# Causal mask of the recurrent layers' attention: a TensorE matmul into the scores of the keys instead of GpSimd fills of the exponentials

## The chip, the cores and the metric

The kernel runs on one core of one Trainium2 chip. The metric is device microseconds from the start to the end of one execution, as the median of several runs; lower is better.

## What is computed

The network has eight blocks with residual connections over x of shape 2 x 256 x 512 (512 tokens). Two of them, the first and the fifth, are the recurrent layers that the change touches. Each reads three 128-wide inputs out of a 512-wide hidden state, runs causal attention with 16 heads of width 8, writes the result back through a gated state update, and then does the same once more with a small gated layer in place of attention. The others (a quantized feed-forward layer, two cross attentions over 512 context tokens, two mixtures of experts, one fake-quantized feed-forward layer) are not touched. The attention of a recurrent layer:

```python
q = rope(q, pos)
k = rope(k, pos)
scores = jnp.einsum('bqhd,bkhd->bhqk', q, k) / np.sqrt(HD).astype(np.float32)
mask = jnp.tril(jnp.ones((l, l), dtype=bool))
scores = jnp.where(mask, scores, jnp.float32(-1e+30))
p = jax.nn.softmax(scores, axis=-1)
o = jnp.einsum('bhqk,bkhd->bqhd', p, v)
```

with b = 2, l = 256, NH = 16, HD = 8.

## The kernel before

All weights and activations sit in SBUF in float32 or float32r. The engines run five instruction streams written out by hand, one function for each stage and engine, and they meet only through semaphores. A Signal such as p_ok counts completions; `p_ok(k, n)` is the value after n completions in layer k. Each engine works its own stream strictly in the order written. There is no planner, and the order around the change is that of the loops below.

In a recurrent layer k (0 or 1) the 16 heads of a batch are taken in NG = 4 groups of GH = 4 heads, so B * NG = 8 groups i in all. The four heads of a group lie in the four bands of 32 partitions. A head needs only 25 rows there: three float32r parts of 8 rows and one more row that carries the negated row maximum. In the profile these matmuls have 25 rows of weights.

Attention runs in two sweeps over the groups:

- First sweep, queries on the partitions. `scores(i)` (lines 617 to 637) starts each bank with the causal matrix, as a matmul of the identity (weights, 128 x 128) with the causal matrix (moving, twice 128 columns; line 624), and adds the scores of four heads (lines 630 and 635). VectorE takes the row maxima (line 1667). They go into the query's extra row, which is transposed again (line 612) and copied to `qT`.
- Second sweep, keys on the partitions. `scores_of_keys(j)` (lines 662 to 674) makes the transposed scores minus the maximum, for two heads of a group at a time: j = 2i and 2i + 1, 16 values of j in a layer. For the first tile of 128 keys it has 256 query columns per head, for the second 128. No mask is in them. The matmul is line 671. ScalarE takes the exponential of 128 x 768 values (line 1255) and counts p_ok. GpSimd then sets to zero what lies above the diagonal, two `affine_select` instructions of 128 x 256 for each j (line 2143), and counts pm_ok. `values(i)` (line 648) multiplies the exponentials of four heads with the values, in four bands of 32 columns. ScalarE copies the result out (`output`), `outputs(i)` transposes it (line 658), and VectorE divides by the sum (lines 1698 and 1701).

TensorE's order in the second sweep is what sets the pace (lines 713 to 735):

```python
for i in range(B * NG):
    ...
    for j in (2 * i + 2, 2 * i + 3):
        if j < 2 * B * NG:
            scores_of_keys(j)
    if i == B * NG - 1:
        pe.wait_ge(*yT_ok(k, 1))
        products(k, 0, 0, 0)
        biases(k, 0, 0).then_inc(w1_ok.sem, 1)
    values(i)
    if i:
        outputs(i - 1)
    if i == NG:
        turn_out(0)
```

`products` is line 759, `biases` line 752, `turn_out` line 680. `scores_of_keys(j)` waits for the exponential of j - 2, since the scores of j use the same PSUM banks. `values(i)` waits for GpSimd's pm_ok of both halves of group i. While the second sweep runs, VectorE also splits a mask into parts in layer 0 (`mask_parts`, lines 1677 to 1680), between its divisions. After the second sweep, ScalarE and VectorE turn the products of line 759 into the state update, and GpSimd takes part in it (`rat_write`).

The causal matrix is `v("causal")`, 128 x 128 float32r, 0 where the column is at most the row and -1e30 elsewhere.

Of the kernel before, what the change touches and what calls it, by code (L numbers as in the profile page):

```python
# [13 lines left out]
ALU = mybir.AluOpType  # L14
# [7 lines left out]
P = 128  # L22
B, S, D = 2, 256, 512
# [22 lines left out]
NG = NH // GH  # L46
# [171 lines left out]
def program(nc, a, out):  # L218


    with ExitStack() as ctx:
        buf = sbuf_map(nc, (nc.sbuf_base + 31) // 32 * 32)
        ps = ctx.enter_context(nc.psum_tensor("ps", [P, 8, 512], F32))

        def v(name):
            return buf[name]

        def signal(name, per):
            return Signal(ctx.enter_context(nc.semaphore(name)), per)

        x, xn, xnT = v("x"), v("xn"), v("xnT")
        identr = v("identr")
# [60 lines left out]
        max_ok = signal("max_ok", B * NG)  # L293
        sk_ok = signal("sk_ok", 2 * B * NG)
        p_ok = signal("p_ok", 2 * B * NG)
        pm_ok = signal("pm_ok", 2 * B * NG)
        o_ok = signal("o_ok", B * NG)
        oT_ok = signal("oT_ok", B * NG)
        ot_ok = signal("ot_ok", B * NG)
# [207 lines left out]
        def _(pe):  # L507
# [81 lines left out]
            def rat_attention(k):  # L589
# [25 lines left out]
                kT, qT = v("kT%d" % k), v("qT%d" % k)  # L615
# [22 lines left out]

                def values(i):
                    b, g = i // NG, i % NG  # L640
                    pe.wait_ge(*pm_ok(k, 2 * i + 2))
                    if i >= 1:
                        pe.wait_ge(*oT_ok(k, i))
                    for kt in range(QT):
                        for r in range(GH):
                            n = S - kt * P
                            pt = v("p%d%d" % (k, i % 2))[:, r, kt * S:kt * S + n]
                            mm = pe.matmul(ps[SLOT * r:SLOT * r + SLOT, 4, kt * P:S],
                                           v("vs%d" % k)[:, b * QT + kt, g * GH + r, :], pt,
                                           start=(kt == 0), stop=True, skip_group_check=True)  # L650
                    mm.then_inc(o_ok.sem, 1)
# [10 lines left out]
                def scores_of_keys(j):  # L662
                    i, half = j // 2, j % 2
                    b, g = i // NG, i % NG
                    if j >= 2:
                        pe.wait_ge(*p_ok(k, j - 1))
                    for kt in range(QT):
                        for r in (2 * half, 2 * half + 1):
                            row = slice(SLOT * r, SLOT * r + 3 * HD + 1)
                            n = S - kt * P  # L670
                            mm = pe.matmul(ps[:, r, kt * S:kt * S + n],
                                           kT[row, g, b * S + kt * P:b * S + (kt + 1) * P],
                                           qT[row, g, b * S + kt * P:(b + 1) * S], start=True, stop=True)
                    mm.then_inc(sk_ok.sem, 1)

                def turn_out(b):
# [34 lines left out]
                turn(0, 1, 6)  # L711
                pe.wait_ge(*sT_ok(k, 5))
                scores_of_keys(0)
                scores_of_keys(1)
                for i in range(B * NG):
                    if i == 1:
                        pe.wait_ge(*sT_ok(k, 6))
# [12 lines that stand above are left out]
# [1372 lines left out]
        def _(pool):  # L2102
            def step(ins):
                link(pool, "pool", ins)
# [6 lines left out]
            def norm(n):  # L2111

                if n == 0:
                    pool.wait_ge(*mv_ok(n, NT))
                    inverse_root(0, NT).then_inc(rstd_ok.sem, NT)
                    return
                for t in range(NT):
                    pool.wait_ge(*mv_ok(n, t + 1))
                    inverse_root(t, t + 1).then_inc(rstd_ok.sem, 1)

            def rat_read(k, half, nout):
                for t in range(NT):
                    pool.wait_ge(*ymv_ok(2 * k + half, t + 1))
                    inverse_root(t * nout, (t + 1) * nout).then_inc(yrstd_ok.sem, 1)

            def rat_pads(k):
                qks, vs_ = v("qks%d" % k), v("vs%d" % k)
                if k:
                    pool.wait_ge(*x_ok(2, 1))
                    pool.wait_ge(*hw_ok(0, 1))  # L2130
                    pool.memset(qks[:, :, :, :, :], 0.0)
                    step(pool.memset(vs_[:, :, :, :], 0.0))
                pool.memset(qks[:, :, 1, :, 3 * HD:3 * HD + 1], -1.0)
                pool.memset(vs_[:, :, :, HD:HD + 1], 1.0).then_inc(pads.sem, 1)

            def rat_attention(k):
                for j in range(2 * B * NG):
                    half = 2 * (j % 2)
                    pool.wait_ge(*p_ok(k, j + 1))

                    for c in (0, 2 * P):
                        m = v("p%d%d" % (k, j // 2 % 2))[:, half:half + 2, c:c + P]
                        ins = pool.affine_select(out=m, in_=m, pattern=[[0, 2], [1, P]], compare_op=ALU.is_ge,  # L2143
                                                 fill=0.0, base=0, channel_multiplier=-1)
                    ins.then_inc(pm_ok.sem, 1)

            def rat_write(k, half):
                i = 2 * k + half
                for b in range(B):
                    ts = slice(2 * b, 2 * b + 2)  # L2150
                    pr, sp, sk = [v("%s%d%d" % (n, k, b)) for n in ("pr", "sp", "sk")]
                    skip = sk[:, :, :].rearrange("p t (s r) -> p t s r", s=HS)
                    last, xlast = [m[:, ts, :].rearrange("p t (h c) -> p t h c", c=C)[:, :, :, C3] for m in (xn, x)]
                    pool.wait_ge(*sp_ok(i, b + 1))
                    step(pool.tensor_tensor(skip, sp[:, :, AS:AS + H].rearrange("p t (s r) -> p t s r", s=HS),
                                            pr[:, :, S0:MW].unsqueeze(2).broadcast_to([P, 2, HS, RH]), ALU.mult))
                    step(pool.tensor_tensor(sk[:, :, :], sk[:, :, :], pr[:, :, 0:H], ALU.mult))
                    if half:
                        step(pool.tensor_tensor(last, last, sk[:, :, :], ALU.add))
                        pool.tensor_tensor(xlast, xlast, last, ALU.add).then_inc(ah_ok.sem, 1)  # L2160
                    else:
                        pool.tensor_tensor(last, last, sk[:, :, :], ALU.add).then_inc(ah_ok.sem, 1)

            def rat(k):
                if k == 0:
                    pool.wait_ge(*id3_ok(0, 1))
                    step(pool.memset(v("qks0")[:, :, :, :, :], 0.0))
                    rat_pads(0)
                norm(RATN[k])
                rat_read(k, 0, 3)  # L2170
                rat_attention(k)
                rat_write(k, 0)
                rat_read(k, 1, 2)
                rat_write(k, 1)
# [133 lines left out]
            def feed3():  # L2308
                root(7, 2)
                root(7, 3)  # L2310
                for i in range(2, len(ITEMS)):
                    if i == 2 * NB3 + 2:
# [14 lines left out]
                               fill=-1e30, base=0, channel_multiplier=1)  # L2327
            pool.affine_select(out=ident0[:, :], in_=ident0[:, :], pattern=[[-1, P]], compare_op=ALU.not_equal,
                               fill=1.0, base=0, channel_multiplier=1).then_inc(ident_ok.sem, 1)
# [3 lines left out]
                                    fill=0.0, base=0, channel_multiplier=1))  # L2333
            pool.affine_select(out=sel[:, :], in_=sel[:, :], pattern=[[C, SLOT]], compare_op=ALU.is_ge,
                               fill=0.0, base=C - 1, channel_multiplier=-1).then_inc(const_ok.sem, 1)
            rat(0)
            feed0()
            context()
            cross(0)
            mixture(0)  # L2340
            rat(1)
            mixture(1)
            cross(1)
# [72 lines left out]
```

## Time and profile before

| what | value |
|---|---|
| median of 3 runs | 806.33 us (806.14 to 807.54) |
| the profiled execution | 805.33 us, of which the span of instructions is 803.6 us |
| TensorE matmul busy | 681.3 us (85%), 4898 instructions |
| VectorE busy | 510.1 us (63%) |
| ScalarE busy | 455.2 us (57%) |
| GpSimd busy | 233.8 us (29%), 382 instructions |
| chain that ended last, by engine | TensorE 72%, VectorE 12%, ScalarE 7%, GpSimd 4% |
| granted TensorE clock, mean | 0.877 of 2.4 GHz |

The shares are of the whole span. The touched stages are two short parts of it, from about 53 to 78 us and from about 451 to 471 us; what the change is worth must be read there. A granted clock of 0.50 stands for 1.2 GHz and 1.00 for 2.4 GHz. The profile calls TensorE's matmuls PE, its weight loads PEld, VectorE DVE, ScalarE ACT and GpSimd POOL.

### The profile page before, as it was taken

How to read it: one execution, taken by the hardware profiler on the slowest of the kernel's cores; microseconds unless marked ns; L12 is line 12 of the kernel's file. 1: busy time of each engine (PE TensorE's matmuls, PEld its weight loads, DVE VectorE, ACT ScalarE, POOL GpSimd, SP SyncE). 2: the span in 40 equal slices, each digit the busy share in tenths (PEclk: the TensorE clock that was granted, in tenths of full speed). 3: DMA queues.
4: the chain of work that ended last, by engine and by line, in shares of the span. 5: the costliest groups of instructions: out<-in, count | busy, mean ns of one | idle time of the engine just before them, and what ended most of it. 6: DMA issues, size and time to landing. Idle time of an engine off the chain costs nothing.

```text
span 803.6 us, 13125 instructions
## 1 busy us (share of the span) xinstructions
PE 681.3 (85%) x4898; PEld 434.9 (54%) x4898; DVE 510.1 (63%) x1253; ACT 455.2 (57%) x633; POOL 233.8 (29%) x382
## 2 busy tenths in 40 slices
PE   4898474599998999997988866819799999969998
PEld 4764353488673444442666634516344444449986
DVE  7666858845365867773567456694677768654561
ACT  3686536466432888886124565531278988754530
POOL 5015304243420111111630332234011133155850
PEclk9956678699995999999988775969699999989999
DMA  9920003100004000000020000000310011013301
GB/s 224 361 100 2 1 1 82 39 1 2 0 1 136 1 2 2 2 2 2 0 93 1 1 1 1 0 0 1 116 68 2 1 48 48 2 46 125 106 1 53
DMA packets 19463, 33.62 MB, mean 42 GB/s; under 512 B 3152, under 2 KB 12904, under 8 KB 19144
## 3 DMA queue, kind: packets, MB, share of 16 engines
q1 hardware_dynamic: 19400, 32.78, 13.2%
q8 instruction: 39, 0.64, 0.3%
q14 instruction: 24, 0.20, 0.1%
HBM read 31.73 MB, written 1.05 MB: 41 GB/s over the span
## 4 chain that ended last, share of the span: by engine, by line
PE 72%; DVE 12%; ACT 7%; POOL 4%; issue 3%; SPq 1%; DMA 0%; DVEq 0%; ACTq 0%; POOLq 0%
PE ps L897 8%; PE ps L945 7%; PE ps L913 7%; PE ps L1073 6%; PE ps L807 5%; PE ps L887 4%; PE ps L925 4%; PE ps L759 3%; PE ps L1017 3%; PE ps L1099 3%; PE ps L849 3%; PE ps L624 1%; PE ps L612 1%; POOL p L2143 1%; PE ps L512 1%
## 5 line engine op out<-in xcount | busy, mean ns | idle before, releaser
L1911 DVE CUSTOM_DVE_ANT_0 junk<-ps,mask_q 128x512 bf16<-128x512 f32 x256 | 166.7, 688 | 62.1 <-PE ps L897 61.1
L1432 ACT ACTIVATE px<-ps 128x1024 f32<-128x1024 f32 x128 | 130.6, 1021 | 23.4 <-PE ps L925 17.6
L897 PE MATMUL ps<-kx,qt 50*128 50x512 f32 x256 | 103.8, 486 | 5.5 <-DVE qst L1911 4.1
L925 PE MATMUL ps<-qm,kx 50*128 50x512 f32 x256 | 96.1, 472 | 0.4 <-ACT ps L1147 0.4
L945 PE MATMUL ps<-px,vx 128*32 128x256 f32 x1024 | 79.6, 386 | 1.2 <-ACT px L1432 1.2
L897 PEld LDWEIGHTS ps<-kx,qt 50*128 50x128 f32 x256 | 44.5, 196 | 51.3 <-DVE qst L1911 24.3
L2241 POOL CAST mh<-qst 128x8 fp32r<-128x8 f32 x32 | 7.2, 224 | 206.8 <-DVE qst L1911 206.8
L913 PE MATMUL ps<-mask,ident 128*32 128x512 bf16 x768 | 61.7, 399 | 1.7 <-ACT px L1432 1.7
L2299 POOL TENSOR_TENSOR wlo<-wraw,whi 128x448 fp32r<-128x448 f32 (+2 forms) x52 | 58.5, 1163 | 12.9 <-ACT whi L1147 10.3
L512 PE MATMUL ps<-identr,xn 128*128 128x128 f32 x128 | 27.0, 358 | 38.8 <-DVE xn L1548 37.3
L1073 PE MATMUL ps<-whi,xqT 128*128 128x448 f32 x128 | 48.2, 377 | 6.0 <-DVE inter L2054 5.5
L2143 POOL TENSOR_SCALAR_AFFINE_SELECT p<-p 128x256 f32<-128x256 f32 x64 | 26.0, 440 | 80.4 <-ACT p L1255 80.4
L1073 PE MATMUL ps<-wlo,xqT 128*128 128x448 f32 x128 | 47.6, 372 | 0.0
L887 PE MATMUL ps<-identr,qst 128*128 128x128 f32 x256 | 43.7, 295 | 2.9 <-POOL qst L2243 2.9
L945 PEld LDWEIGHTS ps<-px,vx 128*32 128x32 f32 x1024 | 28.0, 110 | 32.1 <-issue 10.9
L887 PEld LDWEIGHTS ps<-identr,qst 128*128 128x128 f32 x256 | 28.2, 145 | 29.7 <-issue 29.6
L925 PEld LDWEIGHTS ps<-qm,kx 50*128 50x128 f32 x256 | 41.3, 189 | 4.3 <-issue 2.9
L512 PEld LDWEIGHTS ps<-identr,xn 128*128 128x128 f32 x128 | 19.3, 183 | 44.8 <-DVE xn L1548 40.9
L2108 POOL TENSOR_SCALAR ve<-mv 128x1 f32<-128x1 f32 (+3 forms) x45 | 12.1, 269 | 84.1 <-DVE mv L1615 38.6
L1147 ACT ACTIVATE qt<-ps 128x512 fp32r<-128x512 f32 x32 | 19.1, 598 | 28.0 <-PE ps L887 28.0
L1667 DVE TENSOR_REDUCE qks<-ps 128x4 f32<-128x512 f32 (+1 forms) x32 | 28.7, 952 | 8.2 <-PE ps L635 8.2
L1147 ACT ACTIVATE ps<-maskk 128x1024 f32<-128x1024 f32 x32 | 32.9, 1029 | 1.1
(310 smaller groups left out, 1525.6 us busy)
## 6 DMA issues: line engine op xcount, KB each, us to landing
wraw<-in_wg SPq DMA_DIRECT2D x4, 896.0 KB, 4.9
wraw<-in_wu SPq DMA_DIRECT2D x4, 896.0 KB, 6.5
mw<-in_mw SPq DMA_DIRECT2D x2, 1552.0 KB, 6.4
wraw<-in_wd SPq DMA_DIRECT2D x4, 768.0 KB, 4.6
gq<-in_gq SPq DMA_DIRECT2D x4, 688.0 KB, 14.9
uq<-in_uq SPq DMA_DIRECT2D x4, 688.0 KB, 18.1
dq<-in_dq SPq DMA_DIRECT2D x3, 768.0 KB, 20.8
mst<-in_maskT SPq DMA_DIRECT2D x4, 512.0 KB, 12.0
```

Source lines behind the costliest of these rows:

```text
L512: mm = pe.transpose(ps[:, 4 + t, c * P:(c + 1) * P], src[:, t, c * P:(c + 1) * P], ident)
L807: pe.matmul(ps[0:w, 2 * m + f % 2, :], v(n)[:, c, fs], v(part)[:, c, :], start=(c == 0 and p == 0), stop=(c == DC - 1 and p == 1))
L887: mm = pe.transpose(ps[:, 7, p * S + qt * P:p * S + (qt + 1) * P], src, ident)
L897: pe.matmul(ps[:, 4 + h, :], v("qt%d" % (u % 2))[rows(h), p * S + qt * P:p * S + (qt + 1) * P], kx[rows(h), gp, b * S2:(b + 1) * S2], star ...
L913: pe.matmul(ps[rs, 2 * (j % 2) + h, :].rearrange("p (n q) -> p n q", n=2), v("ident3")[:, :], v("mask3")[:, kt * (P // SLOT) + c:kt * (P / ...
L925: return pe.matmul(ps[:, 2 * (j % 2) + h, :], kx[rows(h), gp, c:c + P], v("qm%d" % (u % 2))[rows(h), :], start=False, stop=True, skip_grou ...
L945: mm = pe.matmul(ps[s0:s0 + SLOT, 6, 0:S], vx[:, b * KT + kt, 2 * gp + h, :], v("px%d" % (j % 4))[:, h, p * S:(p + 1) * S], start=(kt == 0 ...
L1073: mm = pe.matmul(ps[:, 2 * m + i % 2, 0:W3], v("xqT")[:, c, t * P:(t + 1) * P], w[:, c * W3:(c + 1) * W3], start=(c == 0 and p == 0), stop ...
L1147: return act.activation(dst, src, ACT.Copy, bias=bias, scale=scale)
L1432: act.activation(v("px%d" % (j % 4))[:, :, :], ps[:, bank:bank + 2, :], ACT.Exp)\
L1911: dve.tensor_tensor_reduce(v("junk")[:, h, :], ps[:, 4 + h, :], v("mask_q")[:, qt, :], 1.0, -3.0e38, ALU.add, ALU.max, qst[:, b * QT + qt, ...
L2299: ins = pool.tensor_tensor(v("wlo%d" % HOME[i])[:, at], v("wraw%d" % (i % WS))[:, at], v("whi%d" % HOME[i])[:, at].bitcast(F32), ALU.subtract)
```

## The change

`scores_of_keys` adds the causal matrix to the diagonal blocks of the scores: for each tile of keys, after the matmuls of the two heads, one matmul for each head with the causal matrix as weights and the identity as the moving operand, 128 columns into the same PSUM region. What is above the diagonal gets -1e30, and its exponential is zero. The product is the transposed causal matrix, as keys are on the partitions here. GpSimd's function `rat_attention` and the semaphore pm_ok go, and `values` waits for ScalarE's p_ok instead.

```diff
-        pm_ok = signal("pm_ok", 2 * B * NG)
...
                 def values(i):
                     b, g = i // NG, i % NG
-                    pe.wait_ge(*pm_ok(k, 2 * i + 2))
+                    pe.wait_ge(*p_ok(k, 2 * i + 2))
...
                         for r in (2 * half, 2 * half + 1):
                             row = slice(SLOT * r, SLOT * r + 3 * HD + 1)
                             n = S - kt * P
-                            mm = pe.matmul(ps[:, r, kt * S:kt * S + n],
-                                           kT[row, g, b * S + kt * P:b * S + (kt + 1) * P],
-                                           qT[row, g, b * S + kt * P:(b + 1) * S], start=True, stop=True)
+                            pe.matmul(ps[:, r, kt * S:kt * S + n], kT[row, g, b * S + kt * P:b * S + (kt + 1) * P],
+                                      qT[row, g, b * S + kt * P:(b + 1) * S], start=True, stop=False,
+                                      skip_group_check=True)
+                        for r in (2 * half, 2 * half + 1):
+                            mm = pe.matmul(ps[:, r, kt * S:kt * S + P], v("causal")[:, :], identr[:, :], start=False,
+                                           stop=True, skip_group_check=True)
                     mm.then_inc(sk_ok.sem, 1)
...
-            def rat_attention(k):
-                for j in range(2 * B * NG):
-                    half = 2 * (j % 2)
-                    pool.wait_ge(*p_ok(k, j + 1))
-
-                    for c in (0, 2 * P):
-                        m = v("p%d%d" % (k, j // 2 % 2))[:, half:half + 2, c:c + P]
-                        ins = pool.affine_select(out=m, in_=m, pattern=[[0, 2], [1, P]], compare_op=ALU.is_ge,
-                                                 fill=0.0, base=0, channel_multiplier=-1)
-                    ins.then_inc(pm_ok.sem, 1)
...
                 rat_read(k, 0, 3)
-                rat_attention(k)
                 rat_write(k, 0)
```

## Rows read from the trace of the kernel before

**Rows 1.** Chain that ended last, 40 to 95 us and 440 to 500 us.

```profile
by line: PE ps L648 12.3%; POOL p L2143 11.3%; PE ps L624 8.5%; PE ps L612 7.1%; ACT p L1255 7.0%; PE ps L671 5.8%; PE ps L658 5.2%; PE ps L759 5.0%; PE ps L630 4.5%; DVE qks L1667 3.2%; DVE u L1743 2.8%; PE ps L680 2.5%; ACT L1298 2.3%; AC
...
85.76 2.76 PE ps L759 x4
...
by line: POOL p L2143 7.5%; ACT p L1255 7.0%; PE ps L759 6.9%; PE ps L624 6.5%; PE ps L612 5.8%; PE ps L648 5.2%; issue 5.0%; ACT L1298 4.3%; PE ps L630 4.1%; PE ps L512 3.6%; PE ps L742 3.6%; PE ps L545 3.3%; DVE u L1743 2.6%; ACT pr L1147
```

**Rows 2.** The fills' own line, whole span: ns min/median/max, first and last start us.

```profile
L2143 POOL TENSOR_SCALAR_AFFINE_SELECT p<-p x64: 401/406/1437, 54.9 to 468.4; 128x256 f32<-128x256 f32 x64
```

**Rows 3.** TensorE in time, layer 0: start, us, line, shape.

```profile
60.17 0.69 PE L658 MATMUL ps<-identr,oT 128*128 128x128 f32 x2
60.79 0.70 PE L671 MATMUL ps<-qT,kT 25*128 25x256 f32 x8
61.42 1.51 PE L648 MATMUL ps<-p,vs 128*32 128x256 f32 x16
62.86 0.69 PE L658 MATMUL ps<-identr,oT 128*128 128x128 f32 x2
```

**Rows 4.** The same, second recurrent layer.

```profile
464.29 0.46 PE L671 MATMUL ps<-qT,kT 25*128 25x256 f32 x8
464.68 0.86 PE L648 MATMUL ps<-p,vs 128*32 128x256 f32 x16
465.47 0.44 PE L658 MATMUL ps<-identr,oT 128*128 128x128 f32 x2
465.84 0.39 PE L671 MATMUL ps<-qT,kT 25*128 25x256 f32 x2
```

**Rows 5.** TensorE in time, first sweep, second recurrent layer.

```profile
441.12 1.22 PE L624 MATMUL ps<-causal,identr 128*128 128x256 f32 x4
442.27 0.69 PE L630 MATMUL ps<-kT,qT 25*128 25x128 f32 x8
442.76 0.42 PE L635 MATMUL ps<-kT,qT 25*128 25x128 f32 x4
443.11 0.58 PE L624 MATMUL ps<-causal,identr 128*128 128x256 f32 x1
```

**Rows 6.** The same, first sweep, layer 0.

```profile
34.81 0.72 PE L624 MATMUL ps<-causal,identr 128*128 128x256 f32 x4
35.45 0.44 PE L630 MATMUL ps<-kT,qT 25*128 25x128 f32 x8
```

**Rows 7.** Weight loads in time, beginning of the stretch of Rows 5.

```profile
441.12 0.93 PEld L624 LDWEIGHTS ps<-causal,identr 128*128 128x128 f32 x4
```

**Rows 8.** Windows: stretch, length, busy us of PE, PEld, DVE, ACT, POOL; granted clock.

```profile
42.00:50.00 8.00, 8.00 (x66) 6.59 (x66) 7.05 (x8) 8.00 (x2) 0.00 (x0) 0.50 0.45 162
60.00:66.00 6.00, 6.00 (x62) 3.08 (x54) 3.97 (x7) 4.23 (x8) 3.59 (x9) 0.50 0.02 5
450.60:454.00 3.40, 1.83 (x25) 1.16 (x28) 0.16 (x1) 2.92 (x4) 1.49 (x4) 0.93 0.00 0
457.50:470.00 12.50, 10.79 (x139) 6.33 (x138) 2.59 (x12) 9.54 (x17) 7.94 (x22) 1.00 0.00 1
```

**Rows 9.** TensorE in time: where the second sweeps begin and end.

```profile
53.27 0.70 PE L671 MATMUL ps<-qT,kT 25*128 25x256 f32 x8
...
76.59 0.48 PE L752 MATMUL ps<-wb,minus 2*128 2x240 f32 x2
77.48 0.86 PE L648 MATMUL ps<-p,vs 128*32 128x256 f32 x16 [0.40 <-POOL p L2143]
...
450.59 0.46 PE L671 MATMUL ps<-qT,kT 25*128 25x256 f32 x8
...
469.61 0.48 PE L752 MATMUL ps<-wb,minus 2*128 2x240 f32 x2
```

**Rows 10.** Groups of instructions, 53 to 76 us: count, busy us, mean ns.

```profile
L1255 ACT ACTIVATE p<-ps 128x768 f32<-128x768 f32 x16 | 12.1, 812 | 5.4 <-PE ps L671 5.4
L1147 ACT ACTIVATE oT<-ps 128x256 f32<-128x256 f32 x7 | 2.7, 384 | 0.7 <-PE ps L648 0.6
```

## Prediction

> **What bounds the kernel now.** I read the page first: TensorE carries most of the chain that ended last, so work added to TensorE is paid for unless it falls into an idle stretch. The change touches only the second sweep of two layers, so I then asked for the chain there. Between 40 and 95 us GpSimd's fills hold 11.3% of 55 us, 6.2 us, and between 440 and 500 us 7.5% of 60 us, 4.5 us [rows 1]. The fills are thus on the path for some 10.7 us; a fill has a median of 0.41 us, though one took 1.44 [rows 2]. That is the gross prize. It is smaller net, since the engine that waits for them, TensorE, is nearly full beside them. In layer 0 it is busy for 6.00 us of 6.00 at a granted clock of 0.50, and in the second layer for 10.79 us of 12.50 at 1.00 [rows 8]; where values do wait for a fill, it is by 0.40 us in the row at 77.48 [rows 9].
>
> The third reading is TensorE in time, where a group i has one stretch of each kind. At the low clock (1.2 GHz) the two halves of the scores of keys take from 60.79 to 61.42, 0.63 us, the values to 62.86, 1.44 us, and a pair of transposes from 60.17 to 60.79, 0.62 us [rows 3]: 2.69 us for a group. At the high clock (2.4 GHz) the same are 0.39, 0.79 and 0.37 us [rows 4]. The reader is to see that the eight matmuls of two halves are so cheap because they run side by side: each uses one band of 32 rows, the row counts all eight in one stretch, and the stretch lasts about as long as its longest band.
>
> **What an added matmul costs.** The causal matmul uses all 128 rows. It can't run beside a band, and it stands between the bands. I fit the price of such a stretch from two rows that share the operand type. Four full matmuls of 256 columns (1024 columns) last 1.15 us until the bands start [rows 5]; 256 + 128 = 384 columns in bands last 0.63 us until the values start [rows 3]. The difference is 640 columns in 0.52 us, 1.23 columns per ns, which is the 1.2 GHz clock; what is left is 0.30 us per stretch, whatever its length. At the high clock 1024 columns take 0.64 us [rows 6] and 384 take 0.39 us [rows 4]: 2.6 columns per ns, with about 0.22 us left. So a stretch of one kind costs its columns plus a bracket of 0.30 us (low clock) or 0.22 us (high clock), for the weights that must be loaded and the array that must run empty. The weight loads show it: that of line 624 begins at 441.12, together with its matmul and not ahead of it [rows 5, 7].
>
> The Trainium skill ("TensorE: Matmul & The Clock Gate", Step-by-step) says that TensorE pulls weight loads ahead of matmuls in flight when the row groups don't conflict or a background buffer takes them. By that rule the bracket would mostly vanish; these rows disagree at a change of kind, and I price that case below as a rival.
>
> **The sum.** One half j now has four stretches in place of a share in one: scores of the first key tile (256 columns), two causal matmuls (256), scores of the second tile (128), two causal matmuls (256). That is 896 columns and four brackets: 0.75 + 1.20 = 1.95 us at the low clock, 0.37 + 0.88 = 1.25 us at the high one. Two halves cost 3.9 us instead of 0.63, or 2.5 instead of 0.39.
>
> ScalarE needs 2 x 0.81 + 0.38 = 2.0 us per group [rows 10], far below the new TensorE round of 3.9 + 1.44 + 0.62 = 5.96 us (or 3.66), so every exponential is ready when TensorE asks, and the new wait of values on p_ok costs nothing. Behind it on TensorE's queue are only the transposes of the group before. The stage becomes purely TensorE-bound, and the fills' 10.7 us are returned in full because I count the stage anew:
>
> - From the first scores of keys to the biases there are 16 halves, 7 values, 6 transposes of outputs, one of turn_out, and line 759.
> - Low clock: 16 x 1.95 + 7 x 1.44 + 7 x 0.62 + 2.76 [rows 1, 3] = 31.2 + 10.1 + 4.3 + 2.8 = 48.4 us.
> - High clock: 16 x 1.25 + 7 x 0.79 + 7 x 0.37 + 1.4 (half of 2.76) [rows 4] = 20.0 + 5.5 + 2.6 + 1.4 = 29.5 us.
> - Before: 76.59 - 53.27 = 23.3 us in layer 0, 469.61 - 450.59 = 19.0 us in the second [rows 9].
>
> **Which clock.** Layer 0 enters its second sweep at 0.50, and a full TensorE kept it there [rows 8]. The nearest thing to the new pattern is the first sweep, where full causal matmuls alternate with bands: from 42 to 50 us TensorE was busy for 8.00 us of 8.00, and the clock stayed at 0.50 [rows 8]. The new pattern has shorter stretches and more brackets than that, and spaces out the values, which filled the stretch at 1.00 in the second layer [rows 4, 8]. So I take the low clock. The second layer starts at 0.93 for 3.4 us [rows 8]; that lets 2.7 halves run 0.70 us quicker, 1.9 us.
>
> The Trainium skill (same page, Why this matters for your kernels) advises to keep TensorE busy to get the full clock; the row of 42 to 50 us speaks against it for this kind of work. The case is a rival.
>
> Layer 0: 48.4 - 23.3 = +25.1. Second layer: 48.4 - 1.9 - 19.0 = +27.5. Behind the biases the last values of layer 0 took 0.86 us, so they ran at the high clock [rows 9]; at the low one they and a pair of transposes take 1.44 + 0.62 instead of 0.79 + 0.37, of which the wait for GpSimd gives back about 0.4, and the second layer's copy waits a little: +0.8 for both. GpSimd's own queue loses 32 waits and stands earlier at the state update, where it waits for VectorE anyway: nothing. No DMA is moved. Sum: +53 us. On the profiled execution's 805.33 us this gives 858.7; the median of the runs is 1.0 us above it, and I predict 859.
>
> **Bounds of the unshown price.** A causal pair with its bracket is in no row. Below: the bracket is nothing, and a half costs 896 columns, 0.75 us. Above: band to full may cost more than full to band, since 442.76 to 443.11 is 0.35 us for 128 columns [rows 5], though a wait for VectorE may be in that; and a 128-column full matmul may run at half pace, for two transposes take 0.62 us [rows 3] where my fit gives 0.51. At half pace a half costs 0.43 us more, 14 us for all 32: 873. I take the fit, as its rows have the operands of the new matmul.
>
> **The rivals.**
>
> - *The second layer finds the high clock again.* It rose there at 457.5 before and stayed for 12.5 us [rows 8]; for it speaks that this came without any help, against it that the values then filled the time. The layer takes 29.5 us and some 1.2 more for a slower opening: +11.7, with +25.1 in layer 0: 843.
> - *Both layers run at the high clock.* Full-array work keeps it up. 29.5 - 23.3 and 29.5 - 19.0 give +6.2 and +10.5: 823.
> - *No brackets* (weights loaded ahead) at the low clock: 16 x 0.75 + 17.2 = 29.2 us for a layer, less some 3 us in the second for its opening: about +13, 819. Against it stands the fit [rows 3 to 7].
> - *The other side: faster.* The removed wait is worth more than the added matmuls. The two stages last 42.3 us together. At the low clock what is left without scores is already 34.4 us, so it can't happen. At the high clock it is 19.0 us, which leaves (42.3 - 19.0) / 32 = 0.73 us for a half; the columns take 0.37, so it decides from a bracket below 0.09 us, where the rows show 0.22. With no bracket ScalarE would bound at 2.0 us a group, 17.8 us a layer: 799. It needs both the clock and the overlap.
>
> **How the numbers follow.** Both low 0.64; the second layer high 0.13; both high 0.08; no brackets 0.10; the other side 0.05. The range goes from 823 to 873: it takes in the first three cases and the upper bound of the matmul's pace, and leaves out the last two. A difference of 0.2%, 1.6 us, is about what a measurement of this kernel can tell from none. Faster by more 0.04, within 0.01, slower 0.95.
>
> **What would show it.** In the profile after, line 671 and the new matmul line should alternate, with 0.9 to 1.0 us between the starts of the first and the second key tile at the low clock; a half takes 1.9 to 2.0 us; values never wait for p_ok; the granted clock is 0.50 through both second sweeps; and the biases start 48 and 46 us after the first scores. I am wrong if a half takes about 0.75 us (no brackets), or if the windows show 1.00 through the stages.

## The result, and the profile after

The changed kernel takes 866.08 us (median of 4 runs, 864.36 to 867.03) beside 806.93 us for the kernel before in the same comparison: a ratio of 1.0732, 95% interval 1.0715 to 1.0749. The profiled execution has a span of 865.3 us against 803.6. Of the 61.7 us between them, 59.6 lie in the two second sweeps: they last 51.9 and 50.0 us from the first scores of keys to the biases, where they lasted 23.3 and 19.0. The other 2.1 us are not at the change. The untouched blocks between the two layers took 2.6 us more, and the profiled execution is the longest of the four (867.03 us).

TensorE in time, layer 0, from the profile after (start us, busy us, line, shape; line 670 is the scores of keys in bands, line 674 the new causal matmul, line 647 the values, line 657 the transposes):

```profile
53.35 0.58 PE L670 MATMUL ps<-qT,kT 25*128 25x256 f32 x2
53.85 0.69 PE L674 MATMUL ps<-identr,causal 128*128 128x128 f32 x2
54.47 0.47 PE L670 MATMUL ps<-qT,kT 25*128 25x128 f32 x2
54.87 0.69 PE L674 MATMUL ps<-identr,causal 128*128 128x128 f32 x2
55.49 0.58 PE L670 MATMUL ps<-qT,kT 25*128 25x256 f32 x2
...
67.67 1.51 PE L647 MATMUL ps<-p,vs 128*32 128x256 f32 x16
69.11 0.69 PE L657 MATMUL ps<-identr,oT 128*128 128x128 f32 x2
69.72 0.58 PE L670 MATMUL ps<-qT,kT 25*128 25x256 f32 x2
```

The four stretches of one half take 0.50, 0.62, 0.40 and 0.62 us from start to start, 2.14 us in all. Two halves cost 4.28 us where they cost 0.63 [rows 3]. Values (1.44 us) and transposes (0.61 us) are what they were. The weight load of a causal stretch begins together with its matmuls at 53.85 us and not ahead of them:

```profile
53.85 0.50 PEld L674 LDWEIGHTS ps<-identr,causal 128*128 128x128 f32 x2 [0.22 <-issue]
```

The windows of the profile after, with the two second sweeps (busy us of PE, PEld, DVE, ACT, POOL; then the granted clock):

```profile
53.30:105.20 51.90, 51.34 (x259) 32.59 (x258) 13.76 (x23) 16.95 (x25) 0.00 (x0) 0.50 0.00 1
481.50:485.00 3.50, 3.50 (x21) 2.57 (x20) 0.19 (x1) 1.65 (x3) 0.00 (x0) 0.90 0.00 0
485.00:531.50 46.50, 45.94 (x240) 28.67 (x239) 2.60 (x12) 15.31 (x23) 0.00 (x0) 0.50 0.00 1
```

TensorE is busy for 51.34 of 51.90 us; the 0.56 us between them are one wait of `turn_out` for VectorE's division, which ends at 89.42 us. ScalarE has a third of its time filled and now waits for the causal matmuls. The clock is 0.50 through both sweeps but for the opening of the second, as the stage of 42 to 50 us had been before [rows 8]. The chain between 53 and 102 us says the same in one line:

```profile
by line: PE ps L674 40.3%; PE ps L670 29.8%; PE ps L647 20.5%; PE ps L657 6.4%; PE ps L682 1.4%; PE ps L611 0.9%; DVE y L1703 0.5%; DVE route L1700 0.4%; issue 0.2%
```

No GpSimd is left in it, where its fills held 11.3% of the chain before [rows 1]. In the 3.5 us at the high clock the price of a half can be read too, 1.31 us from 481.45 to 482.76:

```profile
481.45 0.39 PE L670 MATMUL ps<-qT,kT 25*128 25x256 f32 x2
481.77 0.44 PE L674 MATMUL ps<-identr,causal 128*128 128x128 f32 x2
482.13 0.33 PE L670 MATMUL ps<-qT,kT 25*128 25x128 f32 x2
482.39 0.44 PE L674 MATMUL ps<-identr,causal 128*128 128x128 f32 x2
482.76 0.38 PE L670 MATMUL ps<-qT,kT 25*128 25x256 f32 x2
```

### The profile page after: what moved, and what is told of

Its sections match the earlier page's. It is cut to its first block, busy times and chain, and to the rows that moved or that the text cites. A ratio compares the mean times of both kernels' runs of the same rounds, so it can differ in the third digit from the quotient of the medians.

```text
span 865.3 us, 13317 instructions
## 1 busy us (share of the span) xinstructions
PE 748.7 (87%) x5026; PEld 482.4 (56%) x5026; DVE 510.3 (59%) x1253; ACT 457.9 (53%) x633; POOL 207.9 (24%) x318
## 4 chain that ended last, share of the span: by engine, by line
PE 76%; DVE 12%; ACT 5%; issue 3%; POOL 3%; SPq 1%; DMA 0%; DVEq 0%; ACTq 0%; POOLq 0%
PE ps L899 7%; PE ps L947 7%; PE ps L915 6%; PE ps L1075 5%; PE ps L809 5%; PE ps L674 4%; PE ps L889 4%; PE ps L927 3%; PE ps L670 3%; PE ps L1019 3%; PE ps L761 3%; PE ps L1101 3%; PE ps L851 3%; PE ps L647 2%; PE ps L744 2%
## 5 line engine op out<-in xcount | busy, mean ns | idle before, releaser
L915 PE MATMUL ps<-mask,ident 128*32 128x512 bf16 x768 | 61.7, 399 | 1.7 <-ACT px L1434 1.7
L2146 POOL TENSOR_TENSOR sk<-sp,pr 128x256 f32<-128x256 f32 x8 | 8.8, 1096 | 225.7 <-DVE sp L1737 225.7
L1700 DVE RECIPROCAL route<-ps 128x8 f32<-128x8 f32 x16 | 3.3, 206 | 88.3 <-PE ps L657 88.3
L1257 ACT ACTIVATE p<-ps 128x768 f32<-128x768 f32 x32 | 26.0, 811 | 51.9 <-PE ps L674 51.9
L674 PE MATMUL ps<-identr,causal 128*128 128x128 f32 x128 | 43.1, 436 | 0.0
L674 PEld LDWEIGHTS ps<-identr,causal 128*128 128x128 f32 x128 | 31.2, 303 | 10.5 <-issue 6.5
```

What stands on the lines that cost most here:

```text
L674: mm = pe.matmul(ps[:, r, kt * S:kt * S + P], v("causal")[:, :], identr[:, :], start=False, stop=True, skip_group_check=True)
L915: pe.matmul(ps[rs, 2 * (j % 2) + h, :].rearrange("p (n q) -> p n q", n=2), v("ident3")[:, :], v("mask3")[:, kt * (P // SLOT) + c:kt * (P / ...
```

## The experiments

All are edits of the changed kernel. In three of them the mask is not the reference's: *a_two_stretches*, *h_quarter_in_bands* and *e_no_mask*; what each leaves out stands with it.

**Are the fills off the path beside the matmuls?** *d_fills_kept* brings `rat_attention` of GpSimd and pm_ok back.

```diff
-                    pe.wait_ge(*p_ok(k, 2 * i + 2))
+                    pe.wait_ge(*pm_ok(k, 2 * i + 2))
```

> The changed kernel with GpSimd's fills and their semaphore back, so both masks are made. Theory (the stage is bound by TensorE alone, exponentials and fills are ready long before values): 866 us within 2. Rival (the fills are still on the path beside the matmuls, and their going gave back up to 10.7 us): 872 us or more.

Measured: 866.11 us, ratio 1.0732 to the kernel before, the same as the changed kernel. The fills' line in its profile, all 64 of them:

```profile
L2146 POOL TENSOR_SCALAR_AFFINE_SELECT p<-p x64: 406/407/412, 56.5 to 528.5; 128x256 f32<-128x256 f32 x64
...
who waited for it (us, times):
```

Nobody waited for them. What the change takes from GpSimd returns nothing once its own matmuls are there.

**Is it the added work, or the change of kind?** *h_quarter_in_bands* keeps every matmul and every column, but each causal matmul uses only the 32 rows of its head's own band. It adds the mask for a quarter of the queries of a tile only.

```diff
-mm = pe.matmul(ps[:, r, kt * S:kt * S + P], v("causal")[:, :], identr[:, :], start=False,
+band = slice(SLOT * r, SLOT * (r + 1))
+mm = pe.matmul(ps[:, r, kt * S:kt * S + P], v("causal")[band, :], identr[band, :], start=False,
```

> The causal matmuls use only the 32 rows of the head's own band (so the mask is added for a quarter of the queries only), with as many matmuls and columns as in the changed kernel but no change of kind. Theory of brackets: halves run side by side again, a group's scores take about 1.15 us against 4.27 at the low clock, 812 to 816 us. Rival (the added matmuls and their columns are the cost, whatever their kind): 850 us or more.

Measured: 817.82 us, ratio 1.0138 (1.0107 to 1.0169), 2 us above the range expected and 32 below the rival. TensorE in time:

```profile
60.84 0.60 PE L670 MATMUL ps<-qT,kT 25*128 25x256 f32 x4
61.22 0.33 PE L675 MATMUL ps<-identr,causal 32*128 32x128 f32 x4
61.33 0.44 PE L670 MATMUL ps<-qT,kT 25*128 25x128 f32 x4
61.54 0.44 PE L675 MATMUL ps<-identr,causal 32*128 32x128 f32 x4
61.91 1.51 PE L647 MATMUL ps<-p,vs 128*32 128x256 f32 x16
```

Each row counts four matmuls: the heads of both halves run side by side again. A group's scores take 1.07 us (60.84 to 61.91) with as many matmuls and columns as the 4.28 us of the changed kernel, at the same low clock. The count of matmuls and columns is not the cost; that a matmul takes the whole array between bands is.

**How many stretches, how many columns?** *f_wide_first* puts the causal matrix first, as one matmul of 256 columns per head for both key tiles, and accumulates the bands on it. The full mask is made in two stretches per half instead of four, with as many columns.

```diff
+for r in (2 * half, 2 * half + 1):
+    o = ps[:, r, :].rearrange("p (n s) -> p n s", n=2)[:, :, 0:P]
+    pe.matmul(o, v("causal")[:, :], identr[:, :].unsqueeze(1).broadcast_to([P, 2, P]), start=True, ...)
 for kt in range(QT):
     for r in (2 * half, 2 * half + 1):
-        pe.matmul(..., start=True, stop=False, ...)
-    for r in (2 * half, 2 * half + 1):
-        mm = pe.matmul(ps[:, r, kt * S:kt * S + P], v("causal")[:, :], identr[:, :], start=False, ...)
+        mm = pe.matmul(..., start=False, stop=True, ...)
```

> The causal matrix goes first, as one matmul of 256 columns per head for both key tiles, then the bands accumulate on it: two stretches per half, two causal matmuls in place of four, as many columns. Theory of brackets with full pace: 0.73 + 0.62 = 1.35 us per half, about 841 us and within 4 us of the two-stretch kernel. Rival (a full matmul of 128 columns takes as long as one of 256): 841 us as well, but the two-stretch kernel is then 7 to 10 us slower than this one.

Measured: 807.28, 819.41 and 820.21 us. The three differ in the level of the clock (0.890 over the whole span in the first, 0.875 in the others), so no single ratio to the kernel before is given; the first is as quick as that kernel (807.01 us). In the profile of the 819.41 us run a half is 1.34 us at the low clock (64.11 to 65.45, 1.35 expected) and 0.78 at the high one:

```profile
64.11 0.79 PE L668 MATMUL ps<-identr,causal 128*128 128x256 f32 x2
64.84 0.69 PE L674 MATMUL ps<-qT,kT 25*128 25x256 f32 x4
65.45 1.51 PE L647 MATMUL ps<-p,vs 128*32 128x256 f32 x16
...
470.05 0.48 PE L668 MATMUL ps<-identr,causal 128*128 128x256 f32 x2
470.46 0.44 PE L674 MATMUL ps<-qT,kT 25*128 25x256 f32 x4
470.83 0.50 PE L668 MATMUL ps<-identr,causal 128*128 128x256 f32 x2
```

The stretches cost what the theory says, but 841 us missed in all three runs. In the profiled one layer 0 ran at 0.55 (34.4 us) and the second layer at 1.00 (21.7 us), where 841 us needs the low clock in both.

*a_two_stretches* and *b_two_stretches_sum* keep the changed kernel's 8 matmuls of a half in another order, with the bands of both key tiles ahead of the four causal matmuls. In *a* every band matmul has the start flag; that of the second tile then makes the causal matmul replace the first tile's diagonal scores instead of adding to them, so that these scores are missing. *b* sets the flag on the first tile only, and computes the full sum.

```diff
-    for r in (2 * half, 2 * half + 1):
-        mm = pe.matmul(..., v("causal")[:, :], identr[:, :], start=False, ...)
+for kt in range(QT):
+    for r in (2 * half, 2 * half + 1):
+        mm = pe.matmul(..., v("causal")[:, :], identr[:, :], start=False, ...)
```

> The same 8 matmuls per half as in the changed kernel, but the bands of both key tiles first and then the four causal matmuls: two changes of kind less. Theory (each stretch of one kind pays a bracket of about 0.3 us at the low clock): the half falls from 2.14 us to 0.62 for the bands plus 0.83 (four causal matmuls at full pace) or 1.05 (at half pace), so 15 to 22 us less in all, 844 to 851 us. Rival (the matmuls themselves are slow, changes of kind are free): 866 us, unchanged.

> The kernel with the bands of both key tiles ahead of the four causal matmuls, with the start flag on the first tile alone, so that the causal matrix is added to both diagonal blocks (in the earlier kernel the second tile's start flag made the causal matmul of the first tile replace its scores). The times should not care: 820 us, with single runs up to 840 where a second sweep falls to the low clock. If the flags matter for time, it differs from 820 by more than 5 us in most runs.

Measured: *a* 819.72 us (819.62, 819.72 and 840.63), ratio 1.0155 (1.0117 to 1.0193); *b* 848.74 us (847.71 to 850.77), ratio 1.0498 (1.0463 to 1.0532). Each missed what was expected of it. *b* landed where *a* was expected, and *a* 24 us below its range. The windows of the two over both second sweeps, *a* first:

```profile
52.60:78.00 25.40, 24.84 (x259) 18.03 (x258) 13.25 (x23) 16.65 (x25) 0.00 (x0) 1.00 0.01 2
454.50:484.40 29.90, 29.34 (x259) 20.36 (x258) 2.83 (x13) 16.64 (x25) 0.00 (x0) 0.83 0.00 1
```

```profile
53.40:97.50 44.10, 43.54 (x259) 30.21 (x258) 13.76 (x23) 16.88 (x25) 0.00 (x0) 0.50 0.00 1
474.70:515.90 41.20, 40.64 (x259) 28.23 (x258) 2.75 (x13) 16.84 (x25) 0.00 (x0) 0.54 0.00 1
```

259 matmuls take 25.4 us at 1.00 and 44.1 us at 0.50. TensorE is as full in one as in the other; only the granted clock differs. At the low clock the four causal matmuls take 1.04 us (62.12 to 63.16) and the bands 0.62:

```profile
61.50 0.69 PE L670 MATMUL ps<-qT,kT 25*128 25x256 f32 x4
62.12 1.11 PE L675 MATMUL ps<-identr,causal 128*128 128x128 f32 x4
63.16 0.69 PE L670 MATMUL ps<-qT,kT 25*128 25x256 f32 x4
```

So four causal matmuls of 128 columns cost 1.04 us where two of 256 cost 0.73: at this length each further one takes 0.21 us, (1.04 - 0.62) / 2, twice its columns at 1.2 GHz and as much as one of 256 columns. At this clock a half of *b* takes 1.66 us (61.50 to 63.16) and one of *f* 1.34, which is what the rival in the expectation of *f* said.

**Does filling the array bring the clock back?** *m_causal_thrice* issues every causal matmul three times; the mask is -3e30, whose exponential is also zero.

```diff
-for r in (2 * half, 2 * half + 1):
+for r in (2 * half, 2 * half + 1) * 3:
```

> The changed kernel with every causal matmul issued three times (the mask is then -3e30, whose exponential is zero too): 8 more full matmuls in each half and no further change of kind. Theory A (the clock stays low in the changed kernel because brackets leave the array empty for much of the time; with it filled the high level returns): a half takes 1.31 + 8 x 0.11 = 2.19 us, values and transposes run at the high clock, about 852 us although TensorE does more. Theory B (the level has nothing to do with it): 2.14 + 8 x 0.215 = 3.86 us per half, about 920 us.

Measured: 916.69 us, ratio 1.1335 (1.1282 to 1.1388): theory B. The six matmuls of a stretch take 1.47 us (61.37 to 62.84), again 0.21 us for each one beyond the pair, and the clock stays at 0.51 and 0.53 in the sweeps. More full matmuls of this kind don't lift it.

**What part of the bracket is the weight load?** *c_bf16_causal* makes bf16 copies of the causal matrix and the identity, on VectorE in the first sweep, and uses them in the added matmuls.

```diff
-v("causal")[:, :], identr[:, :], start=False
+v("cau16")[:, :], v("ide16")[:, :], start=False
```

> The changed kernel with the causal matrix and the identity of the added matmuls in bf16, all stretches as they were. Theory (four brackets per half remain and only the 128-column full matmul gets its own pace back): a pair takes 0.51 us or less against 0.62 at the low clock, a half 1.9 us against 2.14, 858 us. Rival (the float32r form of the full matmul is what is slow): under 840 us.

Measured: 846.12 us, ratio 1.0488 (1.0467 to 1.0508), between the two expectations. The stretches of a half at the low clock:

```profile
61.28 0.39 PE L675 MATMUL ps<-ide,cau 128*128 128x128 bf16 x2
61.60 0.47 PE L671 MATMUL ps<-qT,kT 25*128 25x128 f32 x2
62.01 0.39 PE L675 MATMUL ps<-ide,cau 128*128 128x128 bf16 x2
62.33 1.51 PE L648 MATMUL ps<-p,vs 128*32 128x256 f32 x16
```

A causal pair is 0.32 us instead of 0.62, which is 0.21 for its 256 columns and 0.11 of bracket. With two pairs in a half this is 0.60 us x 32 = 19 us, and 20 were won. The weight loads point to the reason, first this kernel's, then the changed kernel's (ns, min/median/max):

```profile
L675 PEld LDWEIGHTS ps<-ide,cau x128: 95/102/119, 53.5 to 505.4; 128*128 128x128 bf16 x128
```

```profile
L674 PEld LDWEIGHTS ps<-identr,causal x128: 186/288/334, 53.9 to 526.5; 128*128 128x128 f32 x128
```

The median load is 0.19 us shorter, which is most of the 0.30 us bracket of a full float32r stretch. The other 0.11 us won on a pair is what its second matmul took beyond its columns. Both operands became bf16 here, so that the weights alone do it is argued from the loads and not shown. The Trainium skill ("TensorE: Matmul & The Clock Gate", Weight-path perf modes) says that weights of 128 columns load faster where their type isn't FP32; these two rows agree in direction.

**What is a free mask worth?** *e_no_mask* has neither fills nor causal matmuls, so that keys after the query count too.

```diff
-for r in (2 * half, 2 * half + 1):
-    mm = pe.matmul(..., v("causal")[:, :], identr[:, :], start=False, ...)
```

> The second sweep without any mask (no fills, no causal matmuls): the gross prize of taking the fills away. Theory (TensorE is nearly full beside the fills): 3 to 6 us less than before, 801 to 804 us. Rival (the fills' 10.7 us on the chain all come back): 796 us.

Measured: 808.58 us beside 807.01, ratio 1.0021 (1.0004 to 1.0037). Both expectations missed: even without any mask the kernel isn't faster. Its second layer ran at 0.57 where the kernel before had 0.91:

```profile
54.00:74.80 20.80, 18.56 (x195) 10.50 (x194) 12.60 (x22) 15.25 (x25) 0.00 (x0) 0.74 0.00 1
451.20:475.00 23.80, 21.90 (x195) 11.79 (x194) 2.85 (x13) 15.57 (x25) 0.00 (x0) 0.57 0.00 1
```

Layer 0 wins 2.6 us on the 23.3 of before and the second layer loses 4.8 on its 19.0. At the same low clock a group takes 2.69 us without the fills, as it did with them [rows 3]:

```profile
458.28 0.70 PE L670 MATMUL ps<-qT,kT 25*128 25x256 f32 x8
...
460.97 0.70 PE L670 MATMUL ps<-qT,kT 25*128 25x256 f32 x8
```

There the fills cost nothing. What they cost at the high clock this run can't tell, since the level of its second layer fell as well.

**Cheaper ways to the full mask.** *g_wide_group* takes the 256-column form for all four heads of a group, then all bands side by side: two stretches per group. *k_wide_bf16* is that in bf16. *p_half_wide_bf16* is *f_wide_first* in bf16, and *q_half_wide_bf16_again* the same kernel once more.

```diff
 # g_wide_group: scores_of_keys(i) for a whole group
+pe.wait_ge(*p_ok(k, 2 * i))
+for r in range(GH):
+    pe.matmul(o, v("causal")[:, :], identr[:, :].unsqueeze(1).broadcast_to([P, 2, P]), start=True, ...)
 # k and p: the bf16 operands
+    pe.matmul(o, v("cau16")[:, :], v("ide16")[:, :].unsqueeze(1).broadcast_to([P, 2, P]), start=True, ...)
```

> Two stretches per group of four heads, the first with four causal matmuls of 256 columns, the second with the bands of all four heads side by side; the full mask is added. Theory (a stretch costs its columns and one bracket, the level of the clock comes on top): a group's scores take 1.77 us at the low clock and 1.03 at the high one, so 827 us if both second sweeps run low, about 802 if both run high, most likely between. Rival (only the number of matmuls counts): half of the changed kernel's extra 59 us, 836 us.

> As the kernel with two stretches per group, but with the causal matrix and the identity in bf16. Theory (256 columns already hide a weight load, so bf16 gains nothing but a shorter first load): within 3 us of it at the same clock. Rival (float32r weight loads set the pace of the causal stretch): 6 us or more quicker.

> Two stretches per half: one bf16 causal matmul of 256 columns for each head, then the bands. Stretch prices from the runs: bf16 0.11 + 0.43 = 0.54 us and bands 0.62 at the low clock, 1.16 us per half against 1.33 for the float32r form; at the high clock 0.27 + 0.38 = 0.65 against 0.78. Theory: 4 to 5 us under the float32r form at the same clock, 805 to 815 us. Rival (bf16 lets the clock fall, as in the changed kernel with bf16): about 822 us.

> The same kernel as the bf16 form with two stretches per half, timed again in more rounds against the kernel before. Theory (at the high clock a group costs 2.44 us of TensorE, against 2.69 at the low clock and about 2.1 at the high one before, so what it wins is the level of the clock in layer 0): ratio 0.994 to 0.999, with single runs near 820 us where a sweep falls to the low clock. Rival (the gain was the luck of one chip): an interval that holds 1.

| kernel | median us | ratio to before (95%) | granted clock in the two sweeps |
|---|---|---|---|
| g_wide_group | 812.05 | 1.0068 (1.0047 to 1.0088) | 0.86, 0.86 |
| k_wide_bf16 | 808.91 | 1.0008 (0.9987 to 1.0029) | 0.76, 1.00 |
| p_half_wide_bf16 | 806.38 | 0.9962 (0.9940 to 0.9984) | 0.99, 1.00 |
| q_half_wide_bf16_again | 806.48 | 0.9988 (0.9977 to 1.0000) | 1.00, 1.00 |

The clocks are those of each kernel's profiled run. *g* lies between its bounds of 802 and 827 us, as expected, and not at the 836 of its rival. *k* is 3.1 us quicker than *g* at another mix of levels, so the two totals don't settle its expectation; its causal stretch does, with 0.94 us (59.66 to 60.60) against 1.11 (59.27 to 60.38) at the low clock: 0.17 us less for four matmuls, about one load, as the theory has it. *p* is inside its 805 to 815 us, with one run of ten at 821.01, and *q* inside its 0.994 to 0.999, though its interval ends at 1.

Two stretches per group pay a wait in place of brackets: the causal stretch needs the banks of all four heads, so at the high clock TensorE stands still until the last exponential is done.

```profile
65.94 0.74 PE L667 MATMUL ps<-identr,causal 128*128 128x256 f32 x4 [0.45 <-ACT p L1257]
```

In bf16 with two stretches per half there is no such wait. A half is 0.69 us at the high clock (60.55 to 61.24), and both sweeps of the profiled run had that clock:

```profile
60.55 0.38 PE L669 MATMUL ps<-ide,cau 128*128 128x256 bf16 x2
60.86 0.44 PE L675 MATMUL ps<-qT,kT 25*128 25x256 f32 x4
61.24 0.39 PE L669 MATMUL ps<-ide,cau 128*128 128x256 bf16 x2
```

It is the change's idea at a price near the old one. It beats the changed kernel by far; over the kernel before its lead was 0.38% in the first comparison and 0.12% in the second, whose interval touches 1, so it is at best a hair faster. Its own median hardly moved between the two (806.38 and 806.48 us); the kernel before had 809.22 us in the first and 807.11 in the second.

## Why the prediction came out as it did

- **Fills are returned, but buy nothing.** Forecast: the stage becomes TensorE-bound and no exponential is late. Shown: no wait of values on p_ok in the profile, and no difference when the fills come back (866.11 against 866.08 us).
- **A full matmul between bands costs a bracket.** Forecast: 0.30 us for each stretch of one kind at the low clock. The band stretches were 0.50 and 0.40 us where the fit gives 0.51 and 0.41. With every causal matmul in its head's own band the group's scores fell to 1.07 us. The Trainium skill ("TensorEngine Tiling (Array Packing)", Key Properties) states that a change of tiling mode drains TensorE; the rows of the changed kernel agree, but they don't tell the drain from the weight load that starts with the stretch. By the bf16 rows that load is likely most of the bracket.
- **The step that was mis-sized is the causal pair.** The fit was made with columns at full pace and gave 0.51 us for a pair; it is 0.62, as the pair of transposes was that the prediction had named and set aside. Its upper bound also priced that row wrongly: 0.43 us on a half charges both matmuls of a pair, but 0.62 against 0.51 is 0.11 on a pair, 0.22 on a half and 7 us in all, which gives 866 and not 873. The second float32r matmul of 128 columns with its own weights takes 0.21 us, not 0.11. The fit had its slope from matmuls of 256 columns, where this can't be seen (*b* against *f* above). That the weight load sets this pace is likely from the bf16 rows, but not shown.
- **The sum.** Forecast: +52.6 us in the two sweeps; shown: +59.6. The pair is 0.19 us on a half (2.14 against 1.95), 6.1 us on 32 halves. The rest is the wait of 0.56 us of `turn_out` in each layer, which the sum had left out, less 0.1 us for each line 759.
- **Behind the biases.** Forecast: +0.8 us, as the last values would run at the low clock. Shown: they ran at the high one, as before, and in sum nothing was lost there.

```profile
105.73 0.86 PE L647 MATMUL ps<-p,vs 128*32 128x256 f32 x16
```

- **The signs.** Of those that were named, the alternation of the two lines, values that never wait, and the clock came as forecast. The distance of the two key tiles was 1.12 us (53.35 to 54.47) and not 0.9 to 1.0, a half 2.14 us and not 1.9 to 2.0, and the biases stood 51.9 and 50.0 us behind the first scores and not 48 and 46: all by the mis-sized pair and the wait.
- **Low clock in both sweeps.** Forecast from the stretch of 42 to 50 us; the windows after show 0.50, and the opening of the second layer at 0.90. The outcome was right, and all six runs of the changed kernel and of *d* lie from 864.36 to 867.18 us. The reason does not hold: filling the array did not lift the level (*m*), and in kernels of nearly the same work it was low in one and high in another (*b* and *a*). So in this step the prediction was right in part by luck.
- **Rivals.** No brackets (819 us) and the faster side (799 us) are excluded by the 0.62 and 0.40 us of the stretches, where columns alone would be 0.21 and 0.11. The two rivals with the high clock (843 and 823 us) are excluded by the 0.50 of the windows. The rows of *a* show what the clock was worth: the same count of matmuls in 25.4 us instead of the 44.1 of *b*.

**Open** is what sets the clock. *a* and *b* differ in one start flag, and so in the values that TensorE works on afterwards, and they also ran on different chips. Neither alone explains it. In layer 0 the level of *a* rose before its second sweep, while both kernels still ran the same instructions: the sixteen transposes ahead of it took 3.09 us in *a* and 3.95 in *b*.

```profile
49.57 3.09 PE L611 MATMUL ps<-identr,qks 128*128 128x128 f32 x16
```

```profile
49.54 3.95 PE L611 MATMUL ps<-identr,qks 128*128 128x128 f32 x16
```

In the second layer of *a* the level fell inside the sweep, on one chip and in an unchanged pattern, with TensorE busy:

```profile
454.50:474.00 19.50, 18.94 (x200) 14.14 (x200) 1.97 (x9) 13.02 (x20) 0.00 (x0) 1.00 0.01 2
476.00:484.00 8.00, 8.00 (x40) 5.13 (x40) 0.86 (x4) 2.39 (x4) 0.00 (x0) 0.50 0.00 0
```

And *p*, on the chip of *b*, had 0.99 and 1.00. That more full matmuls of this kind lift the level was refuted by *m*; that bf16 alone does, by *c*, at 0.54 in both sweeps. Exchanging the data of *a* and *b* on one chip was not tried.

## What to carry to other kernels

Before moving a small job onto TensorE, count the changes of kind that it brings, not only its columns: here 128 columns between bands of 32 rows cost the overlap of the bands and a bracket of 0.3 us at the low clock. If the full-array part can't be avoided, gather it in one stretch of long matmuls, give it bf16 weights where its values allow it, and start the accumulation with it. And look first at what the removed work is worth: a kernel without any mask was no faster than the one with GpSimd's fills, though a lower clock in one layer took part of what it won.

## What the runs showed of the hardware that was not expected

- A second start flag in the same PSUM bank, on other columns, made a later matmul without the flag replace what the first had written: with it the first tile's diagonal scores were lost, and without it the sum was right. The reference with just these scores set to zero is off by a relative 0.898, and so is the output of *a*.
- The granted clock of a full TensorE differed between near twins: 1.00 and 0.83 in one, 0.50 and 0.54 in the other, 29 us of run time apart. Within one sweep it fell from 1.00 to 0.50, and TensorE was busy for 8.00 of 8.00 us at the lower level.
- A float32r load of 128 x 128 weights has a median of 288 ns where a bf16 one has 102, both mostly at the low clock; the shortest are 186 and 95.
- In a row of float32r matmuls of 128 columns, each with its own weights, every further one takes 0.21 us at the low clock, as long as the columns of one of 256.
